# A cross-attention and feed-forward kernel: its first eight sequences issued in another order on five engines

**Trace summary.** How to read it: one execution, slowest core, us unless ns; L and a number is a source line. 1 busy time by engine, 2 the same in 40 slices (tenths; PEclk the granted TensorE clock), 3 DMA queues, 4 the chain that set the end, 5 groups by cost and what they waited for, 6 DMA issues and landing times.

```text
span 1298.6 us, 19119 instructions
## 1 busy us (share of the span) xinstructions
PE 1222.6 (94%) x6224; PEld 627.4 (48%) x6224; DVE 818.1 (63%) x1422; ACT 628.3 (48%) x1122; POOL 294.8 (23%) x405
## 2 busy tenths in 40 slices
PE   3777999999999999999999999999999999999998
PEld 1443545545454454545445454544545455454543
DVE  4574666666666766666666666667666666665532
ACT  1444455454545545354454545545454554545332
POOL 3232213131221313131131212213122231311100
PEclk9787999999999999999999999999999999999999
DMA  8875624326252442525334252433525343251000
GB/s 221 175 164 74 154 83 139 114 83 172 64 154 83 127 126 74 173 65 154 90 110 143 68 163 73 147 106 98 149 71 150 88 131 114 95 150 42 1 33 33
DMA packets 91329, 144.66 MB, mean 111 GB/s; under 512 B 12768, under 2 KB 24032, under 8 KB 91232
## 3 DMA queue, kind: packets, MB, share of 16 engines
q1 hardware_dynamic: 87968, 140.30, 36.2%
q0 software_dynamic: 3264, 3.15, 3.0%
HBM read 85.20 MB, written 50.33 MB: 104 GB/s over the span
## 4 chain that ended last, share of the span: by engine, by line
PE 42%; issue 35%; POOL 12%; DVE 7%; DMA 2%; SPq 1%; ACT 1%; DVEq 0%; POOLq 0%; ACTq 0%
PE bank L642 11%; PE bank L684 11%; PE bank L676 9%; POOL x_t L325 6%; POOL attn_lo L317 4%; DVE act_raw L892 2%; PE bank L700 2%; PE bank L548 2%; PE bank L582 2%; PE bank L533 2%; DVE x_t L869 1%; POOL rstd L304 1%; DMA lo_scratch<-xT_lo 1%; DMA kbd<-kT 1%; DVE negmax L842 1%
## 5 line engine op out<-in xcount | busy, mean ns | idle before, releaser
L842 DVE TENSOR_REDUCE negmax<-bank 128x4 f32<-128x512 f32 x256 | 175.4, 690 | 223.7 <-PE bank L582 223.4
L438 ACT ACTIVATE gate<-bank 128x512 bf16<-128x512 f32 x256 | 152.2, 595 | 278.9 <-PE bank L676 278.9
L684 PE MATMUL bank<-xqT,wg 128*128 128x512 bf16 x1024 | 263.0, 379 | 2.8 <-DVE act_raw L892 2.7
L676 PE MATMUL bank<-xqT,wg 128*128 128x512 bf16 x1024 | 264.1, 380 | 0.0
L700 PE MATMUL bank<-wl,act_raw 128*128 128x512 fp8e4 x1024 | 250.1, 380 | 0.0
L404 ACT ACTIVATE probs<-bank 128x512 f32<-128x512 f32 x256 | 144.8, 592 | 163.1 <-PE bank L605 102.5
L892 DVE TENSOR_TENSOR act_raw<-bank,gate 128x512 fp8e4<-128x512 f32 x256 | 175.0, 684 | 48.3 <-PE bank L684 39.8
L317 POOL TENSOR_TENSOR attn_lo<-attn,attn_hi 128x512 fp32r<-128x512 f32 x64 | 81.8, 1279 | 478.7 <-ACT attn_hi L418 478.7
L684 PEld LDWEIGHTS bank<-xqT,wg 128*128 128x128 fp8e4 x1024 | 97.7, 98 | 128.9 <-DVE act_raw L892 14.6
L582 PE MATMUL bank<-kbd,xT_hi 128*128 128x512 f32 x256 | 139.5, 545 | 18.3 <-DMA kbd<-kT 9.8
L700 PEld LDWEIGHTS bank<-wl,act_raw 128*128 128x128 fp8e4 x1024 | 89.7, 98 | 117.4 <-issue 28.0
(11 more groups left out here) (60 smaller groups left out, 1419.0 us busy)
## 6 DMA issues: line engine op xcount, KB each, us to landing
qT<-hi_scratch SPq DMA_DIRECT2D x128, 256.0 KB, 3.7
x_t<-in_x SPq DMA_DIRECT2D x64, 256.0 KB, 2.8
hi_scratch<-xT_hi SPq DMA_DIRECT2D x64, 256.0 KB, 2.0
lo_scratch<-xT_lo SPq DMA_DIRECT2D x64, 256.0 KB, 2.2
qT<-lo_scratch SPq DMA_DIRECT2D x64, 256.0 KB, 3.3
kbd<-kT SPq DMA_DIRECT2D x256, 64.0 KB, 2.6
out<-out_t SPq DMA_DIRECT2D x64, 256.0 KB, 2.1
ctx_t<-in_ctx SPq DMA_DIRECT2D x16, 256.0 KB, 3.1
```

What stands on the lines that cost most here:

```text
L438: nc.scalar.activation(gate[t % 2][:], g_bank[t % 2][:], ACT.Gelu_apprx_tanh).then_inc(gelu_done, 1)
L676: mm = nc.tensor.matmul(g_bank[m % 2][:], wg8[:, 0, c, m * P:(m + 1) * P], xqT[q % 2][:, c, :], start=(c == 0), stop=(c == KC - 1))
L684: mm = nc.tensor.matmul(f_bank[m % 2][:], wg8[:, 1, c, m * P:(m + 1) * P], xqT[q % 2][:, c, :], start=(c == 0), stop=(c == KC - 1))
L842: nc.vector.tensor_reduce(negmax[s % 2][:].rearrange("p (j g) -> p g j", j=J)[:, g, :], b[:].rearrange("p (j t) -> p j t", j=J), AX.X, ALU ...
```

**Timings so far.**

| | before |
|---|---|
| device time, median of 3 | 1300.64 us (1298.39 to 1301.96) |
| profiled execution | 1300.2 us, span 1298.6 us |
| mean granted TensorE clock | 0.982 |
| PE busy | 1222.6 us (94%) |
| DVE busy | 818.1 us (63%) |
| ACT busy | 628.3 us (48%) |
| POOL busy | 294.8 us (23%) |

**Task.**

```python
# x (64, 128, 512), ctx (64, 128, 128), all float32; 16 heads of 32, 4 key groups, 4 heads per group
n = layernorm(x)
scores = einsum("bghsd,bgtd->bghst", heads(n), groups(ctx)) / sqrt(32)   # keys and values: ctx
x = x + merge(einsum("bghst,bgtd->bghsd", softmax(scores), groups(ctx))) @ Wc.T + bc
y = layernorm(x).astype(fp8e4m3)
act = gelu(y @ fp8(w_gating[0])) * (y @ fp8(w_gating[1]))                # 512 -> 2048, in bf16
return x + act.astype(fp8e4m3) @ fp8(w_linear)                          # 2048 -> 512
```

**Patch.** In the fill alone, each engine's program is put in another order, and banks and waits follow. SyncE loads two sequences instead of four ahead of the first step, issues `Wc` and `bc` behind the transfers of step 0, one sequence of `x` behind those of each step, and the key spreads ahead of the reads from scratch. TensorE takes the values of `j-3` near the head of a step. VectorE divides ahead of the third maximum, and the first norm moves to the end of its step. ScalarE turns keys and takes reciprocals ahead of the exponentials. The turned maxima go to bank 5, and the waits that shared bank 0 leave; the gating weights load one step later.

```diff
         def maxT_bank(s):
-            return bank[0] if s < 2 * R else emax_bank[1] if s % R != 2 else emax_bank[0]
+            return bank[5] if s < 2 * R else emax_bank[1] if s % R != 2 else emax_bank[0]
...
@@ -225,25 +225,23 @@
 
             load_x(0)
             load_ctx(0)
-            for k in range(1, R):
-                load_x(k)
-            sp.dma_start(wc_f32, Wc.rearrange("(r p) c -> p r c", p=P)).then_inc(wc_in, 16)
-            sp.dma_start(bc_rows[:], bc.rearrange("(a n) -> a n", a=1).broadcast_to([P, D])).then_inc(bc_in, 16)
-            sp.wait_ge(c_dve, 3)
+            load_x(1)
             for j in range(STEPS):
                 if filled(j):
                     queries_hi(j)
                     queries_lo(j)
-                if j < R:
-                    load_x(R + j)
-                if j == 1:
-                    load_ctx(1)
-                if filled(j):
-                    queries_hi_back(j)
-                    queries_lo_back(j)
                     if j == 0:
                         sp.wait_ge(c_pool, 5)
                     keys_spread(j)
+                    queries_hi_back(j)
+                    queries_lo_back(j)
+                if j == 0:
+                    sp.dma_start(wc_f32, Wc.rearrange("(r p) c -> p r c", p=P)).then_inc(wc_in, 16)
+                    sp.dma_start(bc_rows[:], bc.rearrange("(a n) -> a n", a=1).broadcast_to([P, D])).then_inc(bc_in, 16)
+                if j < 6:
+                    load_x(2 + j)
+                if j == 1:
+                    load_ctx(1)
                 if filled(j - 1):
                     maxima(j - 1)
                 if R <= j < 2 * R:
...
-            for i in range(2):
-                nc.gpsimd.memset(kbd[i][:].rearrange("p j g t -> p (j g t)").bitcast(F32), 0.0).then_inc(c_pool, 1)
...
             rstd_first(0)
+            for i in range(2):
+                nc.gpsimd.memset(kbd[i][:].rearrange("p j g t -> p (j g t)").bitcast(F32), 0.0).then_inc(c_pool, 1)
             rstd_first(1)
             for j in range(STEPS):
+                if filled(j - 1):
+                    load_gating(j - 1)
+                if first_quad(j - 4):
+                    rstd_second(j - 4)
                 if filled(j + 2):
                     rstd_first(j + 2)
                 if filled(j):
                     bias(j)
-                    load_gating(j)
                 if filled(j - 3) and j - 3 < 6:
                     attn_low(j - 3)
-                if first_quad(j - 4):
-                    rstd_second(j - 4)
                 if j >= FILL:
                     rstd_first(j)
...
@@ -451,22 +450,22 @@
                     keys_hi(j + 1)
                 if first_quad(j - 6):
                     turned(j - 6)
+                if filled(j):
+                    keys_turned(j)
+                if filled(j - 3):
+                    reciprocal(j - 3)
+                if j == 2:
+                    for c in range(J):
+                        weights_hi(c)
                 if filled(j - 2):
                     exp(j - 2, 0)
                     exp(j - 2, 1)
-                if filled(j):
-                    keys_turned(j)
-                if j == 2:
-                    for c in range(J):
-                        weights_hi(c)
-                if filled(j - 3):
-                    reciprocal(j - 3)
+                if filled(j - 3) and j - 3 < 6:
+                    attn_high(j - 3)
                 if filled(j - 2):
                     exp(j - 2, 2)
                 if first_quad(j - 5):
                     widen(j - 5)
-                if filled(j - 3) and j - 3 < 6:
-                    attn_high(j - 3)
                 if filled(j - 2):
                     exp(j - 2, 3)
             reciprocal(FILL - 1)
...
                 if s >= 1:
                     pe.wait_ge(qlo_done, s)
-                if filled(s) and s >= 2:
-                    pe.wait_ge(nT_done, s - 1)
                 if s % R == 0 and s >= FILL:
...
                 if filled(s):
                     b = bank[5]
-                    if (s, g) != (0, 0):
+                    if g >= 1:
                         pe.wait_ge(max_done, G * s + g)
+                    elif s >= 1:
+                        pe.wait_ge(nT_done, s)
...
             def maxima_turned(s):
                 i = s % R
                 pe.wait_ge(max_done, G * s + G)
-                if filled(s):
-                    pe.wait_ge(qlo_done, min(FILL, s + 2))
-                elif i == 0:
+                if not filled(s) and i == 0:
                     pe.wait_ge(qlo_done, s + R)
...
                 if m == 0 and q == 0:
-                    pe.wait_ge(nT_done, FILL)
+                    pe.wait_ge(qlo_done, FILL)
...
             pe.wait_ge(c_pool, 3)
-            pe.wait_ge(c_dve, 3)
             for j in range(STEPS):
                 if filled(j):
                     queries_turned(j)
                     keys_turned(j)
                 if filled(j - 1):
                     scores_for_max(j - 1, 0)
+                if j == 2:
+                    pe.wait_ge(c_dve, 3)
+                    for c in range(J - 1):
+                        turn_weights(c)
+                if filled(j - 3):
+                    values(j - 3)
+                if filled(j - 1):
+                    scores_for_max(j - 1, 1)
                 if filled(j - 2):
                     scores(j - 2, 0)
                     scores(j - 2, 1)
-                if filled(j - 1):
-                    scores_for_max(j - 1, 1)
                 if first_quad(j - 4):
                     projection(j - 4, 0)
+                if filled(j - 1):
+                    scores_for_max(j - 1, 2)
                 if j == 2:
-                    for c in range(J - 1):
-                        turn_weights(c)
-                if filled(j - 1):
-                    scores_for_max(j - 1, 2)
-                if filled(j - 3):
-                    values(j - 3)
+                    turn_weights(J - 1)
                 if filled(j - 2):
                     scores(j - 2, 2)
-                if j == 2:
-                    turn_weights(J - 1)
+                if first_quad(j - 4):
+                    projection(j - 4, 1)
                 if filled(j - 1):
                     scores_for_max(j - 1, 3)
                 if first_quad(j - 4):
-                    projection(j - 4, 1)
+                    projection(j - 4, 2)
                 if filled(j - 2):
                     scores(j - 2, 3)
-                if first_quad(j - 4):
-                    projection(j - 4, 2)
                 if filled(j - 1):
                     maxima_turned(j - 1)
                 if first_quad(j - 5):
...
             norm_first(0)
+            keys_lo(0)
+            normed(0)
+            norm_first(1)
             nc.vector.memset(ones_f[:], 1.0).then_inc(c_dve, 1)
             for i in range(R):
                 nc.vector.memset(kT[i][KR:KR + 1, :].bitcast(F32), 1.0)
-            normed(0)
             dve.wait_ge(c_pool, 3)
             nc.vector.tensor_copy(ident_b[:], ident_f[:]).then_inc(c_dve, 2)
-            keys_lo(0)
-            norm_first(1)
             for j in range(STEPS):
                 if filled(j):
                     queries_lo(j)
-                if filled(j + 2):
-                    norm_first(j + 2)
                 if filled(j - 1):
                     maximum(j - 1, 0)
+                if filled(j + 1):
+                    keys_lo(j + 1)
                 if first_quad(j - 5):
                     quantize(j - 5)
-                if filled(j + 1):
-                    keys_lo(j + 1)
                 if filled(j - 1):
                     maximum(j - 1, 1)
-                if j == 1:
-                    weights_sorted()
                 if j == 2:
                     for c in range(J - 1):
                         weights_lo(c)
-                if filled(j + 1):
-                    normed(j + 1)
+                if filled(j - 3):
+                    divide(j - 3)
                 if filled(j - 1):
                     maximum(j - 1, 2)
                 if j == 2:
                     weights_lo(J - 1)
+                if filled(j + 1):
+                    normed(j + 1)
                 if filled(j - 1):
                     maximum(j - 1, 3)
-                if filled(j - 3):
-                    divide(j - 3)
+                if filled(j + 2):
+                    norm_first(j + 2)
                 if filled(j - 1):
                     maxima_turned(j - 1)
+                if j == 1:
+                    weights_sorted()
                 if first_quad(j - 4):
                     residual(j - 4)
                 if j >= FILL:
```

**Forecast.** The prediction took the fill, the first 130 us or so, to be bounded by transfers and the order of dependent work. Its terms 3 + 2 + 4 + 4 = 13 us off 1300.6 gave 1287.6, predicted as 1287.5 us, range 1275 to 1299.

**Effect.** The edit cost 0.7% of the run time.

The changed kernel takes 1309.61 us (median of 4 runs, 1308.44 to 1310.69), the kernel before 1300.34 us in the same comparison: ratio 1.007, 95% interval 1.0056 to 1.0084. It is slower by about 9 us. The profiled execution took 1308.44 us, span 1306.6 us.

The account below looks back on a forecast made before the run.

Parts of the forecast that it names:

- At the start I count only 2 us: Start of the fill: third sequence loads behind Wc, VectorE meets its norm early; most of 13 us given back, 2 gained.
- The spread keys ahead of the store and the reads: Fill transfers near 95 to 107 us: spread issued ahead of store and reads, the 3.25 us store leaves the path; about 3 us.
- The turned maxima in bank 5: Fill, TensorE: the 5.2 us wait for the maxima's copy before queries goes, next sequence's maxima wait instead; 4 us gained.
- the earlier values, reciprocal and division: Fill, 40 to 130 us: projection work fills TensorE's gaps; by estimate 4 us of remaining idle time, no clock credit.
- The other side: Fill steps: late norms wait on loads, division delays maxima, some 1 us in eight steps; about 1305 us, slower chance 0.08.

**Why the prediction was wrong.**

The forecast was 1287.5 us, 13 us faster; the measured time is 1309.6 us, about 9 us slower. **The main cause is that the change issues each load of `x` last in the very step at whose end VectorE meets its norm; before, two steps lay between the two.** VectorE waits 38.3 us for `x` in the fill where it waited 3.4 us, and only behind that norm makes the low part of the next sequence's queries, for which SyncE stands ahead of its next load. So a step becomes a loop, of 14.3 us. With two more sequences loaded ahead and nothing else altered the kernel takes 1286.3 us; with the load only moved forward in its step, 1286.5 us. Everything else in the change together is worth 13 us to the better; the late loads cost 23 us. With the loads put ahead the first gated product, with which VectorE's part of the feed-forward begins, comes 22.0 us earlier than in the changed kernel: 6.2 us of this stand ahead of the first score product of the softmax, 15.8 us behind it. In the old order on every engine, the late loads alone take the kernel to 1349.2 us, 50 us more than before.

**The step that failed: "At the start I count only 2 us."** The prediction saw that the third sequence loads behind `Wc` and that VectorE, in order, meets its norm ahead of other work. Its sum priced that once, at the start, as a gain cut short to 2 us, and put the same wait in the later steps at nothing. Two things were wrong. The start does not gain: the first score product of the softmax comes at 45.76 us, 13.1 us later than before (32.66 us). And the pattern returns in each step: the fourth to eighth sequences are loaded the same way, each behind four spreads and three reads. One lap, added up from the chain after (a landing of 7.1 us, a norm of 0.7, a low part of 0.6, a store, four spreads and three reads of 5 us), gives 13.4 us, longer than the step of 10.4 us measured with the loads put ahead. With the landings of the kernel before (3.4 us as the median of 12 loads from 0 to 130 us, 8.7 us the longest) the same sum gives 9.7 to 15.0 us: it would have shown the danger, not the size. The prediction never asked how many steps lay between the issue of a load and its use.

**A forecast near 13 us, without the loop, is in part luck.** With the loads put ahead the kernel gains 12.7 us, close to the forecast sum. But the start, forecast at 2 us gained, comes 6.9 us later than before, and the stretch behind it gains 20.7 us where 11 were forecast: two errors that cancel.

**The spread keys ahead of the store and the reads, 3 us.** The prediction misread the diff in one point: the spread is still issued behind the low part's store, and only the reads, which wait for that store to land, now come behind it. The mechanism was right all the same: neither the store's transfer nor the spread's is on the chain of the changed kernel up to 130 us, and a spread lands in 2.4 us (median from 0 to 130 us) where it took 6.1. What this is worth alone was not measured, and it is not safe: with the load moved forward in its step a spread of 7.74 us is on the chain again.

**The turned maxima in bank 5 (4 us) and the earlier values, reciprocal and division (4 us).** Right in kind. With the loads put ahead, TensorE's wait for the copy of the turned maxima is nearly gone, 5.2 us before:

```profile
PE bank L583 <- DVE negmaxT L850: 0.2, 1, 0.2
```

With the loop it is 17.1 us, because that copy stands behind the norm in VectorE's program. As a sum the two terms look too small: with the loads put ahead, the stretch from the first score product of the softmax to the first gated product takes 81.6 us (39.58 to 121.20) where it took 102.3 us (32.66 to 134.95): 20.7 us gained against 11 forecast for the late spread, the bank and the order together, of which a start 6.9 us later takes a third back. Some of the 20.7 us may be work that was done during the later start; the net gain at the first gated product is 13.8 us. Even with the loop the stretch fell to 97.4 us. The forecast gave no credit for the clock; the mean granted clock from 40 to 130 us was 0.75 before, 0.82 after and 0.89 with the loads ahead, so part of the gain may be faster products. How much was not taken apart.

**The other side.** The prediction named "the norms put late in each step wait on the later loads, and the division holds back the third and fourth maxima", at 1305 us and a chance of 0.08. Its first half is what happened. Its second half is the reverse of what happened: with the division put back behind the fourth maximum the kernel takes 1319.8 us, 10 us more. The mechanism was in hand, then, and was priced at 1 us a step without adding up a lap. Nor does its sum come out: eight steps of 1 us on 1287.6 us make 1295.6 us, not 1305, and do not cancel a gain of 13.

**Not foreseen: the memsets.** GpSimd's two memsets now run beside VectorE's first normalization, which takes 3.75 us in place of 0.55. Putting them back ahead of it moves the first score product of the softmax 3.1 us forward and the first gated product 1.4 us; the kernel then takes 1306.5 us, 3.1 us less, with overlapping intervals. It is the smaller part of the loss.

Two things stay open. One is what keeps the start 6.9 us late even with the loads ahead. The chain there, ahead of the first score product of the softmax at 39.58 us, shows two long transfers, both issued later than `Wc` and `bc`:

```profile
19.14 8.25 DMA hi_scratch<-xT_hi
29.72 9.61 DMA qT<-negmaxT
```

The second carries 8 KB of maxima, which took 1.8 us as a median before. No run moved `Wc` and `bc` alone, so whether they are the cause is not shown. The other is how the 20.7 us divide between the bank, the order and the clock.

**What to carry to other kernels.**

When a transfer moves in an in-order program, follow it to its use and from there back to its own next issue: if another in-order engine stands at that use and the issuer stands at that engine, this is a loop, and its lap (landing, use, what the user must do for the issuer, the issues ahead of the next load) is the least that a step can take. Here it was 14.3 us, where steps of 10.4 us were possible. Compare that lap with the step before judging anything else in the change. A load issued a few places too late hid a reordering worth 13 us completely; the cure was to move the issue, and nothing on the engines that computed.

**What the runs showed of the hardware.**

- How long a load of 256 KB was on its way did not follow from its place in a step. Issued behind three reads and four spreads it took 6.3 to 7.2 us in the changed kernel (7.8 us where `Wc` and `bc` stood ahead of it too) and 2.7 to 3.6 us in the old order with late loads; issued ahead of them it took 2.7 to 10.0 us, all by the traces. What decides it stays open. The issues took their own time: SyncE needed 4.9 us of a lap (43.22 to 48.14 us in the changed kernel) to issue a store, four spreads and three reads.
- VectorE's normalization of 128x512 float32 from SBUF to SBUF took 0.54 us alone and 3.75 us beside two GpSimd memsets of 1.80 us each: it started 0.08 us behind the first and ended only after both. The Trainium skill, page "SBUF — State Buffer", section "Who interferes with whom", says that VectorE's `tensor_scalar`, in a mode that uses both ports, contends with GpSimd for a shared port pair, and that the one that issues second is blocked until the other's instruction ends. The trace agrees, with a block that lasted across two of them, issued one behind the other; that the normalization ran in that mode is not shown.
